# Scan stage: ScalarE stretches three of the twelve heads of the steps, and the causal mask moves from the scores into the exponents

### What is the reference?

```python
dA = dt * A                                   # log decay of one step, per head
Acum = cumsum(dA, axis=-1)                    # inside a chunk
diff = Acum[..., :, None] - Acum[..., None, :]
tri = tril(ones((CHUNK, CHUNK), bool))
Lmat = where(tri, exp(diff), 0.0)             # decay from step s to step q
xdt = xc * dt[..., None]
Y_diag = einsum('bcqhn,bcshn,bchqs,bcshp->bcqhp', Cc, Bc, Lmat, xdt)
states = einsum('bcqhn,bchq,bcqhp->bchpn', Bc, exp(Acum[..., -1:] - Acum), xdt)
Y_off  = einsum('bcqhn,bchpn,bchq->bcqhp', Cc, prev, exp(Acum))
```

### Which lines change?

GpSimd stretches nine heads only. ScalarE makes the other three, for each of the two parts: six activations of 128x56 a unit, a Copy of the mask with a column of scales, placed between the exponential of unit n+1 and the copies of unit n+2. VectorE's product that masks the scores goes away. In its place TensorE adds a constant product to each half of the exponents, one more 128x336 matmul a half: it puts -2^100 where the mask is zero, so that the exponential is 0 there. Two more constants are prepared once.

```diff
         @block.gpsimd
             def steps(n):
                 for part, r in ((w_high, DA_HIGH), (w_low, DA_LOW)):
-                    ins = pool.tensor_tensor(part[P][:], per_head(record(n, r), SIDE), seen.unsqueeze(1).to_broadcast([128, HEADS, SIDE]), ALU.mult)
+                    theirs = record(n, r)[:, ACT_HEADS:].unsqueeze(2).to_broadcast([128, HEADS - ACT_HEADS, SIDE])
+                    ins = pool.tensor_tensor(part[P][:, ACT_HEADS:], theirs, seen.unsqueeze(1).to_broadcast([128, HEADS - ACT_HEADS, SIDE]), ALU.mult)
                 ins.then_inc(w_ready[P], 1)
...
         @block.tensor
             def spans(n):
                 done(pe, w_ready, n)
+                done(pe, first_w_ready, n)
                 done(pe, e_ready, n - 1)
                 for half in range(2):
+                    pe.matmul(diff_ps[:, half, 0:HH * SIDE], unseen_r[:], never_r[:].rearrange("p h q -> p (h q)"), start=True, stop=False)
                     for part in (w_high, w_low):
                         ins = pe.matmul(diff_ps[:, half, 0:HH * SIDE], later_r[:], part[P][:, half * HH:(half + 1) * HH].rearrange("p h q -> p (h q)"),
-                                        start=(part is w_high), stop=(part is w_low))
+                                        start=False, stop=(part is w_low))
...
         @block.scalar
+            def first_steps(n):
+                P, c = unit(n)
+                wait_loaded(act, n)
+                done(act, diff_ready, n - PAIRS)
+                for part, r in ((w_high, DA_HIGH), (w_low, DA_LOW)):
+                    for h in range(ACT_HEADS):
+                        ins = act.activation(part[P][:, h], seen, ACT.Copy, scale=record(n, r)[:, h:h + 1])
+                ins.then_inc(first_w_ready[P], 1)
...
             for n in range(UNITS):
                 if n + 1 < UNITS:
                     decays_between(n + 1)
                 if n + 2 < UNITS:
+                    first_steps(n + 2)
+                if n + 2 < UNITS:
                     take_turned(n + 2)
                     decays(n + 2)
...
         @block.vector
-            def mask_scores(n):
-                P, c = unit(n)
-                done(dve, g_ready, n)
-                scored = misc_ps[P][:, G:G + SIDE]
-                dve.tensor_tensor(scored, scored, seen, ALU.mult).then_inc(gm_ready[P], 1)
...
                 if n + 1 < UNITS:
-                    mask_scores(n + 1)
                     step_in(n + 1)
                     to_end(n + 1)
                     weigh(n + 1)
...
+    unseen = (i[:, None] < SIDE) & np.where(back, i[:, None] > pos, i[:, None] < pos)
+    never = np.where(i[:, None] == q, -2.0 ** 100, 0.0)
```

More of the change, by code:

```diff
@@ L1247, in scans @@
         UNITS = SIDE * PAIRS
[L1248 to L1251, removed]
+        masks = S.sb("masks", [128, 5 * 128 + 2 * SIDE])
+        later, upto, forward, backward, unseen = (masks[:, at * 128:(at + 1) * 128] for at in range(5))
+        seen, never = (masks[:, 5 * 128 + at * SIDE:5 * 128 + (at + 1) * SIDE] for at in range(2))
+        later_r, unseen_r = (S.sb(n, [128, 128], F32R) for n in ("later_r", "unseen_r"))
+        never_r = S.sb("never_r", [128, HEADS // 2, SIDE], F32R)
+        ACT_HEADS = 3
         later_b, upto_b, forward_b, backward_b = (S.sb(n, [128, 128], BF16) for n in ("later_b", "upto_b", "forward_b", "backward_b"))
@@ L1277, in scans @@
         stored = [S.sem2(f"stored{P}") for P in range(PAIRS)]
-        (w_ready, xdt_ready, turned, diff_ready, e_ready, xdd_ready, m_ready, off_ready, toff_ready, kept_ready,
-         st_ready, s_ready, yd_ready, y_ready, bct_ready, ecum_ready, factors_ready, g_ready, gm_ready) = (
-            S.sem2(n) for n in ("w_ready", "xdt_ready", "turned", "diff_ready", "e_ready", "xdd_ready", "m_ready",
+        (w_ready, first_w_ready, xdt_ready, turned, diff_ready, e_ready, xdd_ready, m_ready, off_ready, toff_ready, kept_ready,
+         st_ready, s_ready, yd_ready, y_ready, bct_ready, ecum_ready, factors_ready, g_ready) = (
+            S.sem2(n) for n in ("w_ready", "first_w_ready", "xdt_ready", "turned", "diff_ready", "e_ready", "xdd_ready", "m_ready",
                                 "off_ready", "toff_ready", "kept_ready", "st_ready", "s_ready", "yd_ready", "y_ready",
-                                "bct_ready", "ecum_ready", "factors_ready", "g_ready", "gm_ready"))
+                                "bct_ready", "ecum_ready", "factors_ready", "g_ready"))
         ahead.stage(S)
@@ L1415, in _ @@
             pe.wait_ge(c_in, 16)
-            pe.wait_ge(masks_ready, 5)
+            pe.wait_ge(masks_ready, 7)
             pe.wait_ge(blank, PAIRS + 1)
@@ L1523, in decays_between @@
                 act.activation(e[P][:].rearrange("p (t h) q -> p t (h q)", t=2), diff_ps[:, :, 0:HH * SIDE], ACT.Exp).then_inc(e_ready[P], 1)
+            def first_steps(n):
[6 more added lines that the diff above has]
+                ins.then_inc(first_w_ready[P], 1)
+            act.wait_ge(c_in, 16)
+            first_steps(0)
             take_turned(0)
             decays(0)
+            first_steps(1)
             decays_between(0)
@@ L1545, in _ @@
             dve.tensor_copy(later_r[:], later).then_inc(masks_ready, 1)
+            dve.tensor_copy(unseen_r[:], unseen).then_inc(masks_ready, 1)
+            dve.tensor_copy(never_r[:], never.unsqueeze(1).to_broadcast([128, HEADS // 2, SIDE])).then_inc(masks_ready, 1)
             for mask, whole in ((later_b, later), (upto_b, upto), (forward_b, forward), (backward_b, backward)):
@@ L1574, in weigh @@
                 done(dve, e_ready, n)
-                done(dve, gm_ready, n)
+                done(dve, g_ready, n)
                 scored = misc_ps[P][:, G:G + SIDE]
@@ L1601, in result @@
                 dve.tensor_tensor(y[P][s][:, c % 2], yd_ps[:, 0:DI], toff[P][:], ALU.add).then_inc(y_ready[P], 1)
-            mask_scores(0)
             step_in(0)
@@ L1907, in lay_out_weights @@
     forward, backward = (np.repeat(d[:, None], 128, 1) for d in (~back, back))
-    arr["masks"] = np.concatenate([later, upto, forward, backward, seen], 1).astype(np.float32)
+    unseen = (i[:, None] < SIDE) & np.where(back, i[:, None] > pos, i[:, None] < pos)
+    never = np.where(i[:, None] == q, -2.0 ** 100, 0.0)
+    arr["masks"] = np.concatenate([later, upto, forward, backward, unseen, seen, never], 1).astype(np.float32)
     return {k: np.ascontiguousarray(v) for k, v in arr.items()}
```

### What did one profiled run look like?

One profiled execution on the slowest core, in us unless ns is written; L12 is line 12 of the kernel. 1 busy time (PEld: TensorE's weight loads), 2 busy tenths in 40 slices (PEclk: granted clock), 3 DMA queues, 4 the chain that ended last, 5 costly groups with the idle time before them and its releaser, 6 DMA issues. The chain is left out here.

```text
span 1161.6 us, 32487 instructions; the slowest of 8 cores (1149.3 to 1161.6 us)
## 1 busy us (share of the span) xinstructions
PE 942.5 (81%) x13046; PEld 830.5 (71%) x13046; DVE 725.1 (62%) x1345; ACT 515.6 (44%) x1251; POOL 616.2 (53%) x530
## 2 busy tenths in 40 slices
PE   2399996788886968999745999888999999991777
PEld 1377785788886855787645899788899888881554
DVE  2622220011125845879975799787899899994995
ACT  2144443333333315779743444333444444441554
POOL 2400000000004035674508999897999999993893
PEclk9999997788887979999876899897999999996799
DMA  9266787888803001344587355676754444416993
GB/s 191 83 191 188 190 203 167 186 186 182 188 19 89 1 8 64 99 132 142 153 229 172 108 143 140 185 212 165 202 149 134 129 125 136 128 53 166 248 266 94
DMA packets 139942, 169.72 MB, mean 146 GB/s; under 512 B 52465, under 2 KB 123409, under 8 KB 137858
## 3 DMA queue, kind: packets, MB, share of 16 engines
q1 hardware_dynamic: 139650, 167.37, 56.4%
q10 hardware_dynamic: 144, 0.29, 0.1%
HBM read 106.89 MB, written 67.95 MB: 151 GB/s over the span
## 5 line engine op out<-in xcount | busy, mean ns | idle before, releaser
L1523 ACT ACTIVATE sc_e<-sc_ps_diff 128x672 f32<-128x672 f32 x112 | 81.8, 730 | 231.1 <-PE sc_ps_diff L1438 231.1
L1475 PEld LDWEIGHTS sc_ps_yd<-sc_xdt,sc_m 64*56 64x56 f32 x5376 | 162.7, 131 | 15.5 <-issue 9.9
L1475 PE MATMUL sc_ps_yd<-sc_xdt,sc_m 64*56 64x32 f32 x5376 | 160.5, 214 | 9.4 <-issue 9.4
L1389 POOL TENSOR_TENSOR sc_w_high<-sc_u,sc_masks 128x672 fp32r<-128x672 f32 x112 | 147.3, 1315 | 12.9 <-PE sc_ps_diff L1438 10.5
L1389 POOL TENSOR_TENSOR sc_w_low<-sc_u,sc_masks 128x672 fp32r<-128x672 f32 x112 | 147.2, 1315 | 0.0
L108 POOL TENSOR_TENSOR mo_gl<-space,mo_gh 96x1344 fp32r<-96x1344 f32 x1 | 4.4, 4421 | 245.7 <-ACT mo_gh L690 245.7
L648 DVE TENSOR_TENSOR space<-tp_ps_tp,space 96x448 f32<-96x448 f32 x42 | 23.3, 613 | 152.7 <-PE tp_ps_tp L615 152.2
L1577 DVE TENSOR_TENSOR sc_m<-sc_e,sc_ps_misc 128x672 f32<-128x672 f32 x112 | 95.1, 849 | 21.8 <-ACT sc_e L1523 21.7
L638 ACT COPY tp_o<-tp_ps_op 56x896 f32<-56x896 f32 x36 | 59.4, 1650 | 104.6 <-PE tp_ps_op L605 104.6
L1438 PE MATMUL sc_ps_diff<-sc_w_high,sc_later_r 128*128 128x336 f32 x224 | 86.0, 388 | 19.0 <-POOL sc_w_low L1389 18.9
L1399 POOL TENSOR_TENSOR sc_kept<-sc_state,sc_ecum 128x384 f32<-128x384 f32 x112 | 94.5, 844 | 1.8 <-DVE sc_state L1592 1.6
(11 more groups left out here) (225 smaller groups left out, 2621.9 us busy)
## 6 DMA issues: line engine op xcount, KB each, us to landing
so_y<-y SPq DMA_DIRECT2D x56, 336.0 KB, 13.2
sc_u<-u SPq DMA_DIRECT2D x56, 224.0 KB
sc_u<-u SPq DMA_DIRECT2D x112, 112.0 KB
y<-sc_y SPq DMA_DIRECT2D x56, 168.0 KB
y<-sc_y SPq DMA_DIRECT2D x112, 84.0 KB
u<-space SPq DMA_DIRECT2D x16, 448.0 KB, 5.6
toeplitz<-tables SPq DMA_DIRECT2D x56, 126.0 KB
gated_w<-pr_xo SPq DMA_DIRECT2D x56, 126.0 KB
```

The lines of the kernel that those rows point to most:

```text
L1389: ins = pool.tensor_tensor(part[P][:], per_head(record(n, r), SIDE), seen.unsqueeze(1).to_broadcast([128, HEADS, SIDE]), ALU.mult)
L1475: ins = pe.matmul(yd_ps[half * HALF:half * HALF + SIDE, cols], m_[P][rows, h], xdt[P][rows, cols], start=True, stop=True)
L1523: act.activation(e[P][:].rearrange("p (t h) q -> p t (h q)", t=2), diff_ps[:, :, 0:HH * SIDE], ACT.Exp).then_inc(e_ready[P], 1)
```

### How long did it take before?

| what | value |
|---|---|
| time, median of 3 runs | 1170.43 us (1168.86 to 1171.6) |
| profiled execution, its own time | 1163.4 us |
| its span, slowest core | 1161.6 us |
| busy share of the span: PE, DVE, ACT, POOL | 81%, 62%, 44%, 53% |
| L1389 POOL, stretched steps, 128x672, two a unit | 1315 ns each |
| L1438 PE, spans, 128x336, four a unit | 388 and 333 ns mean |
| L1561 DVE, mask of the scores, 128x56, one a unit | 215 ns mean |
| L1523 ACT, exponential, 128x672, one a unit | 730 ns |
| L1000 ACT, copy of 128x448, no scale from a column | 536 ns |
| mean granted TensorE clock over the span, by core | 0.907 to 0.921 |

### What was expected?

The prediction took a loop over ScalarE and TensorE as the bound: 3.35 + 0.31 + 0.55 = 4.2 us a unit, 470 us over 112 units, plus 14 us at lower clock: 484 instead of 424, so 1230 us (1188 to 1275).

### Did it help?

Run time went up by 9.4%.

| | before | after |
|---|---|---|
| median of the runs | 1169.64 us | 1277.43 us |
| range | 1162.23 to 1171.6 | 1274.81 to 1282.53 |
| span of the profiled execution, slowest core | 1161.6 us | 1278.2 us |
| scans, first to last exponential, that core | 421.7 us | 528.2 us |
| scans, first to last exponential, all eight cores | 405.6 to 421.7 us | 525.9 to 529.1 us |

The changed kernel is slower by 9.4% (ratio 1.0944, 95% interval 1.0904 to 1.0985). The ratios in this document leave out the executions in which the cores of one die ran slower at a lower granted clock; the medians are of all executions. From first to last exponential the scans took 106.5 us more on the slowest core, where the median of the kernel rose by 107.8 us.

A forecast was written before the change was run, and what follows sets the result against it.

The forecast's parts named there:

- direction: Whole kernel: slower, chance 0.90; faster 0.06; within 0.2% 0.04.
- the loop: Scans, ScalarE and TensorE: spans, exponential, activations, copies, scores, spans; predicted at 3.35 + 0.31 + 0.55 = 4.2 us a unit.
- GpSimd's relief: GpSimd's two stretched steps in the scans: 1.31 to about 0.98 us each, not worth much alone as TensorE needs 3.35 us.
- the price of one activation: ScalarE's six added activations in the scans: 0.17 us each, 1.0 us in all, between 0.10 and 0.35 us apart.
- the slack: Scans, from the end of ScalarE's last copy to scores: 0.46 us, leaving 0.55 us of the activations past it.
- stretches at the lower clock: Scan stage: some 14 us of them stay, added to the 470 us of 112 units.
- TensorE's two products: Two 128x336 products added on TensorE: about 0.155 us each, 0.31 us a unit, so at least 3.66 us a unit.
- The fear that waits of TensorE in every unit would cost clock: Scans: a clock falling because TensorE waits in every unit would cost more than the sum, so the range reaches further up.
- way to the other side: Scans: activations 0.06 us apart hide, TensorE sets 3.66 us, low-clock stretches vanish; 112 units take 412 us, kernel 1158 us.

### Why was the prediction right in direction and mechanism and too low in size?

The prediction was 1230 us, between 1188 and 1275; 1277.43 us was measured, above the whole range. The direction and the loop were foreseen. Two terms of the sum were too small, a third was too large and hid a part of that, and one remark on GpSimd's relief was wrong.

**Main cause, shown.** The kernel became slower because ScalarE's six activations were put between the exponential of one unit and the copies that the next scores wait for. A unit is one of the 112 equal steps of the scans. Its scores (a small product on TensorE) need ScalarE's copies; the spans (TensorE's product that makes the exponents) stand behind the scores; the exponential on ScalarE needs the spans; and the next copies stand behind the exponential. That is a loop over two engines, and the six activations made it longer. It took 4.74 us a unit at full clock, where TensorE alone needs 3.67 us, and TensorE waited 0.88 us in every unit (94.4 us in 107 units). With the same six activations made one unit earlier, behind those copies, the kernel took 1183.16 us instead of 1277.43, and the unit was 3.67 us.

**The step that failed first: the price of one activation.** The prediction took 0.17 us each, 1.0 us in all, between bounds of 0.10 and 0.35. The trace after has 331 ns for one activation of 128x56 with a column of scales, and starts 0.23 us apart: 1.39 us in all, 0.39 us a unit more. The lower bound came from two 12-column operations without a column of scales that start 0.06 us apart; they were the wrong relatives. The nearer one was in the trace: a column of scales made 448 columns take 664 ns where a plain copy took 536. The prediction used it for its upper bound alone and set the term nearer to the lower one. The Trainium skill, "ScalarE: Activation LUTs", section "What ACT_TABLE_LOAD costs", gives for an activation with one pointer operand 280 ns + 0.833 ns a column, and about 93 ns of overlap back to back. An estimate by that rule is 327 ns for 56 columns and starts 234 ns apart; the trace after agrees, with 331 ns and 0.23 us. With one head on ScalarE instead of three the unit was 3.82 us, which is four times 0.23 us less than 4.74.

**The second step that failed: the slack.** This is the time that ScalarE could lose before the next scores wait for it. The prediction took 0.46 us, from the end of ScalarE's last copy (814.86) to the start of scores (815.32). That distance is not all free. In the kernel after, where scores do wait for this copy, they start 0.15 us after its end (906.58 to 906.73). So only 0.31 us could be filled.

**How the two make the miss.** 0.39 + 0.15 = 0.54 us a unit over the predicted 4.2 us, times 112 units, is 60 us. Against it, the prediction kept 14 us for stretches at the lower clock, for which it showed no row. Nearly all of it went away: the stage took 528.2 us, and 111 distances of 4.74 us are 526. 1230 + 60 - 12 gives 1278 us. So it was luck that the miss was 47 us and not 60.

**TensorE's two products were sized right.** The term was 0.31 us a unit. With the three heads on ScalarE, no products and VectorE masking the scores as before, the unit was 4.43 us, 0.31 us less, and the kernel 1247.11 us: the products cost some 30 us of the 108. With the mask in the exponents and all heads on GpSimd the unit was 3.67 us and the kernel 1178.89 us, 1.3% above before (1.0071 to 1.0191).

**GpSimd's relief was undervalued.** The prediction said that the shorter steps of GpSimd are not worth much alone, since TensorE needs its 3.35 us a unit anyway. One step fell from 1.31 to 1.03 us, close to the 0.98 that was forecast. In the kernel before, TensorE waited for GpSimd's steps one unit in three late in the stage, 7.5 us in 100. With the activations moved and the products left out the kernel took 1152.54 us against 1166.28, ratio 0.9892 (0.9851 to 0.9932). With the products in, TensorE's own time is 3.67 us a unit. The kernel with the activations moved and the kernel with all heads on GpSimd both had a unit of 3.67 us and stood 1.5% and 1.3% above before, so no gain from the relief could be measured there.

**The clock did not fall.** The fear that waits of TensorE in every unit would cost clock was not borne out: from 700 to 1000 us TensorE was busy 81% and the granted clock was 1.00, the 2.4 GHz level. Two rows of the kernel after (window, its us, busy of each engine, PEclk, DMA):

```profile
700.00:800.00 100.00, 81.29 (x1843) 75.98 (x1837) 70.73 (x127) 64.83 (x276) 63.24 (x67) 1.00 0.48 133
800.00:900.00 100.00, 81.51 (x1848) 76.00 (x1840) 70.96 (x127) 64.83 (x276) 67.06 (x72) 1.00 0.58 159
```

Before, with more work and rarer but longer waits (up to 3.0 us), the clock of the whole stage was 0.94; after it was 0.98. The range had been drawn further up for this risk. It was passed all the same, by the terms above.

**The way to the other side.** The prediction's way to a faster kernel needed activations 0.06 us apart, a TensorE that sets 3.66 us a unit, and no more stretches at the lower clock. The second part came true in the kernel with the activations moved, and even there the kernel was at 1183.16 us, not at 1158. There the low-clock stretches had not vanished:

```profile
700.00:800.00 100.00, 95.12 (x2134) 89.53 (x2130) 80.29 (x147) 75.55 (x319) 73.90 (x79) 0.93 0.61 169
```

What made the clock fall in those stretches no run here shows.

### What carries over to other kernels?

When work moves to an idle engine, look at where it stands in that engine's order before looking at its share: ScalarE was busy 44% and still the change cost 9.4%, since the work stood ahead of what the next unit waited for. Write the loop out, start to start, from the first operation back to the same one a unit later, with the hop between engines in it. Only the difference between the busiest engine's own time for a unit and the length of this loop may be filled. Many small operations are priced by their distance of starts, taken from rows with the same kind of operands. If the same work can be made a unit earlier and behind the hand-over, do that, and then see whether it still pays.

### What did the runs show of the hardware?

- Short activations cost mostly their fixed part: with a column of scales, 56 columns took 331 ns and 448 columns 664 ns. Three heads by two parts, 336 columns in six pieces, took 1.39 us of ScalarE, while one exponential of 672 columns took 0.73 us and let the next start after 0.63 us.
- From ScalarE to a waiting TensorE: the small matmul started 0.15 us after the end of the copy that it waited for.
- GpSimd's product went from 1315 ns at 672 columns to 1031 ns at 504: a quarter less work took 22% off.
- A waiting TensorE kept its full clock: 0.89 us of wait in each 4.74 us, in a steady rhythm, left the granted clock at 1.00 for 300 us.
